# Bias-row mask on ScalarE, output scales on GpSimd, low parts from PSUM

## The diff under test

The mask of the rounded bias row is made by ScalarE, as an activation with the mask as its scale, in place of a GpSimd multiplication. The eight products that make `ash` are made by GpSimd, after the row scales of each group, and `x1` waits for them. For unit 1 (block 0, group B), ScalarE takes the two rounded high parts first, VectorE takes the low parts from PSUM and the high parts, and the full copies come last; TensorE waits for the high parts alone, and for the full copies ahead of the bank's next use.

```diff
--- before.py
+++ after.py
@@ -199,6 +199,7 @@
         w_exp, w_exp2, c_exp = sem("w_exp"), sem("decay_exp"), sem("cond_exp")
         cond_sum = sem("cond_sum")
         kmin_ready, exp_ready = sem("args_ready"), sem("exp_ready")
+        ash_ready, x_split = sem("ash_ready"), sem("x_split")
         ekv_ready, own_ready, forward_done, scaled = sem("ekv_ready"), sem("own_ready"), sem("forward_done"), sem("forward_scaled")
         scans_done, den_ps, num_ps, den_taken = sem("scans_done"), sem("den_psum"), sem("num_psum"), sem("den_taken")
         seed_step, r0_ready, ratio_ready = sem("seed_step"), sem("r0_ready"), sem("ratio_ready")
@@ -257,10 +258,6 @@
             for m in (ident, identb):
                 nc.gpsimd.affine_select(out=m[:], in_=m[:], compare_op=ALU.not_equal, fill=1.0, base=0,
                                         pattern=[[-1, P]], channel_multiplier=1).then_inc(ident_ready, 1)
-            pool.wait_ge(b01hi_ready, 1)
-            pool.wait_ge(ident_ready, 2)
-            nc.gpsimd.tensor_scalar(b01hi[:], b01hi[:].bitcast(F32), ident[0:3, 1:2], None, ALU.mult)\
-                .then_inc(b01_masked, 1)
             pool.wait_ge(b01_masked, 1)
             nc.gpsimd.tensor_tensor(b01r[:], b01hi[:].bitcast(F32), b01in[:], ALU.subtract).then_inc(b01_ready, 1)
             pool.wait_ge(wmax_part, 2)
@@ -280,9 +277,17 @@
                 nc.gpsimd.tensor_tensor(a[:, :, 2], asi[:, ts], a[:, :, 0].bitcast(F32), ALU.subtract).then_inc(rows_ready, 1)
                 nc.gpsimd.tensor_scalar(asx[g][:, ts], amx[g][:, ts], wsc[:, 0:1], None, ALU.mult).then_inc(rows_ready, 1)
 
+            def hidden_scale(n):
+                g, t = divmod(n, GTT)
+                pool.wait_ge(arh_ready, n + 1)
+                nc.gpsimd.tensor_scalar(ash[g][:, t:t + 1], amh[g][:, t:t + 1], wsc[:, 1:2], None, ALU.mult).then_inc(ash_ready, 1)
+
             pool.wait_ge(wrec_ready, 1)
             for b in range(BATCH):
                 row_scales(b)
+                if b % BPG == BPG - 1:
+                    for n in range(b // BPG * GTT, (b // BPG + 1) * GTT):
+                        hidden_scale(n)
 
         @block.scalar
         def _(act):
@@ -404,6 +409,17 @@
             def bias_row_high():
                 act.wait_ge(b01_in, 16)
                 nc.scalar.copy(b01hi[:], b01in[:]).then_inc(b01hi_ready, 1)
+                act.wait_ge(b01hi_ready, 1)
+                act.wait_ge(ident_ready, 2)
+                nc.scalar.activation(b01hi[:], b01hi[:].bitcast(F32), ACT.Copy, scale=ident[0:3, 1:2]).then_inc(b01_masked, 1)
+
+            def x_high(c):
+                act.wait_ge(xt_ps, CK + c + 1)
+                nc.scalar.copy(xt_hi[B][:, c], psum[:, y_bank(B) + c]).then_inc(x_split, 1)
+
+            def x_copy(c):
+                act.wait_ge(xlo_ready, CK + c + 1)
+                nc.scalar.copy(xf[B][:, c], psum[:, y_bank(B) + c]).then_inc(x_ready, 2)
 
             decay_exps()
             exps(0)
@@ -497,8 +513,10 @@
             tanh1(7)
             gelu(0, 7)
             h_high(0, 7)
-            x_full(1, 0)
-            x_full(1, 1)
+            x_high(0)
+            x_high(1)
+            x_copy(0)
+            x_copy(1)
             for u in range(1, UNITS):
                 i, g = divmod(u, 2)
                 chunks = range(4) if u == 1 else (range(2) if g == A else range(2, 4))
@@ -631,7 +649,6 @@
                 step(nc.vector.tensor_reduce(a, pre[:, n % 2], AX_X, ALU.max, apply_absolute_value=True))
                 step(nc.vector.reciprocal(rc, a))
                 nc.vector.tensor_scalar(rc, rc, Q, None, ALU.mult).then_inc(arh_ready, 1)
-                nc.vector.tensor_scalar(ash[g][:, t:t + 1], a, wsc[:, 1:2], None, ALU.mult)
 
             def hidden_clip(n):
                 dve.wait_ge(q16_ready, n + 1)
@@ -643,6 +660,7 @@
                 g, t = divmod(n, GTT)
                 if t == 0:
                     dve.wait_ge(xb2_ready, g + 1)
+                dve.wait_ge(ash_ready, n + 1)
                 dve.wait_ge(y0_ps, n + 1)
                 nc.vector.scalar_tensor_tensor(xt1[:, n], output0_psum, ash[g][:, t:t + 1], xt1[:, n],
                                                ALU.mult, ALU.add).then_inc(x1_ready, 1)
@@ -661,8 +679,13 @@
 
             def x_low(v, c):
                 g = v % 2
-                dve.wait_ge(x_ready, 2 * (CK * v + c + 1))
-                nc.vector.tensor_tensor(xt_lo[g][:, c], xf[g][:, c], xt_hi[g][:, c].bitcast(F32),
+                src = xf[g][:, c]
+                if v == 1:
+                    dve.wait_ge(x_split, c + 1)
+                    src = psum[:, y_bank(B) + c]
+                else:
+                    dve.wait_ge(x_ready, 2 * (CK * v + c + 1))
+                nc.vector.tensor_tensor(xt_lo[g][:, c], src, xt_hi[g][:, c].bitcast(F32),
                                         ALU.subtract).then_inc(xlo_ready, 1)
 
             def h_low(u, m):
@@ -967,6 +990,8 @@
                     for part, x in ((0, xt_hi), (1, xt_hi), (0, xt_lo)):
                         if m == 0 and x is xt_lo:
                             pe.wait_ge(xlo_ready, CK * u + c + 1)
+                        elif m == 0 and part == 0 and u == 1:
+                            pe.wait_ge(x_split, c + 1)
                         elif m == 0 and part == 0:
                             pe.wait_ge(x_ready, 2 * (CK * u + c + 1))
                         mm = nc.tensor.matmul(psum[:, n % 2], w1s[i % 2][:, c, part, m * P:(m + 1) * P], x[g][:, c],
@@ -981,6 +1006,8 @@
                     pe.wait_ge(wlo_ready, 4 * i + 4)
                 if n == 0:
                     pe.wait_ge(ratio_ready, PAIRS)
+                if n == HK:
+                    pe.wait_ge(x_ready, 4 * CK)
                 pe.wait_ge(hlo_ready, n + 1)
                 for c in range(CK):
                     for part, h in ((0, h_hi), (1, h_hi), (0, h_lo)):
```

## The program it belongs to

```python
def bi_wkv(r, k, v, w, u, time_emb):          # k and v are the same tensor here
    tf = sigmoid(sum(time_emb, -1))
    decay = exp(-exp(w)) * (0.5 + 0.5 * tf)
    ek = exp(min(k, 30.0)); ekv = ek * v
    # a forward and a backward scan: a = a * decay + ekv, b = b * decay + ek
    euk = exp(min(u + k, 30.0))
    num = nf + nb - ekv + euk * v
    den = df + db - ek + euk
    return sigmoid(r) * (num / max(den, 1e-8)) * (0.8 + 0.2 * tf)

def ffn0(x, W1, B1, W2, B2):                  # quantised layer
    X1_q, sX1 = quantize_rowwise(x)           # absmax of a row, 127 steps
    W1_q, sW1 = quantize_global(W1)
    X2 = gelu_tanh(X1_q @ W1_q.T * (sX1 * sW1 / 127**2) + B1)
    X2_q, sX2 = quantize_rowwise(X2)
    W2_q, sW2 = quantize_global(W2)
    return X2_q @ W2_q.T * (sX2 * sW2 / 127**2) + B2

def ffn1(x, W1, B1, W2, B2, LN_G, LN_B):      # six blocks, hidden size 1024
    for i in range(6):
        x = gelu(x @ W1[i].T + B1[i]) @ W2[i].T + B2[i] + x
        if i < 5: x = layernorm(x, LN_G[i], LN_B[i])
    return x

x = x + ffn0(bi_wkv(x, side, side, w0, u0, cond), ...)
x = x + ffn1(bi_wkv(x, side, side, w1, u1, cond), ...)
```

## Baseline

| | |
|---|---|
| median of 3 runs | 413.01 us (412.56 to 413.53) |
| profiled execution | 412.84 us, span 411.0 us, mean granted clock 0.974 |
| PE busy | 352.4 us, 86% |
| DVE busy | 297.5 us, 72% |
| ACT busy | 266.4 us, 65% |
| POOL busy | 17.1 us, 4%, 31 instructions |
| chain that ended last | PE 66%, DVE 27%, issue 3%, DMA 3%, ACT 1% |

### One profiled run, no edit

One profiled execution on the slowest core, in us unless ns is written; L12 is line 12 of the kernel. 1 busy time (PEld: TensorE's weight loads), 2 busy tenths in 40 slices (PEclk: granted clock), 3 DMA queues, 4 the chain that ended last, 5 costly groups with the idle time before them and its releaser, 6 DMA issues.

```text
span 411.0 us, 5141 instructions
## 1 busy us (share of the span) xinstructions
PE 352.4 (86%) x1800; PEld 287.4 (70%) x1800; DVE 297.5 (72%) x639; ACT 266.4 (65%) x379; POOL 17.1 (4%) x31
## 2 busy tenths in 40 slices
PE   0008778669899998799999999999999999999995
PEld 0008544557667886688888888888888888888883
DVE  4999999999994684695866668494766759484423
ACT  6358759939899576465774847566684856557441
POOL 1700210010100000000000000000000000000000
PEclk9999959959999999999999999999999999999999
DMA  7700000000330003302011111102011110000101
GB/s 236 306 0 0 2 1 0 2 1 2 102 104 0 0 3 102 102 18 86 2 54 49 53 51 50 53 0 86 18 52 53 51 53 0 1 2 0 53 0 51
DMA packets 7487, 18.47 MB, mean 45 GB/s; under 512 B 803, under 2 KB 4131, under 8 KB 7206
## 3 DMA queue, kind: packets, MB, share of 16 engines
q1 hardware_dynamic: 7168, 17.96, 13.0%
q10 hardware_dynamic: 294, 0.19, 0.3%
HBM read 17.10 MB, written 1.05 MB: 44 GB/s over the span
## 4 chain that ended last, share of the span: by engine, by line
PE 66%; DVE 27%; issue 3%; DMA 3%; ACT 1%; DVEq 0%; SPq 0%; ACTq 0%
PE psum L972 30%; PE psum L987 30%; DVE sums L557 5%; DVE sums L538 2%; PE psum L998 2%; DVE sums L539 2%; PE psum L1011 2%; DMA kt<-k_ch_dram 1%; DVE small L631 1%; DVE xn L570 1%; DMA stage<-w_dram 1%; DVE w1s L660 1%; DVE small L593 1%; DVE xn L568 1%; DVE xn L572 1%
## 5 line engine op out<-in xcount | busy, mean ns | idle before, releaser
L373 ACT ACTIVATE gs<-psum,cols 128x512 f32<-128x512 f32 x96 | 66.1, 689 | 92.2 <-PE psum L972 92.0
L987 PE MATMUL psum<-h_hi,w2s 128*128 128x512 f32 x384 | 118.9, 391 | 3.9 <-DVE h_lo L673 3.9
L972 PE MATMUL psum<-xt_hi,w1s 128*128 128x512 f32 x384 | 120.6, 395 | 0.0
L673 DVE TENSOR_TENSOR h_lo<-gs,h_hi 128x512 fp32r<-128x512 f32 x96 | 66.1, 688 | 45.5 <-ACT h_hi L381 44.1
L987 PEld LDWEIGHTS psum<-h_hi,w2s 128*128 128x128 f32 x384 | 71.6, 188 | 19.4 <-DVE h_lo L673 4.8
L972 PEld LDWEIGHTS psum<-xt_hi,w1s 128*128 128x128 f32 x384 | 70.3, 188 | 13.6 <-issue 0.2
L972 PE MATMUL psum<-xt_lo,w1s 128*128 128x512 f32 x192 | 74.9, 390 | 0.0
L987 PE MATMUL psum<-h_lo,w2s 128*128 128x512 f32 x192 | 74.8, 390 | 0.0
L381 ACT CAST h_hi<-gs 128x512 fp32r<-128x512 f32 x96 | 59.4, 622 | 2.8
L888 PE MATMUL psum<-ident,eu 128*128 128x128 f32 x64 | 16.1, 341 | 39.1 <-DVE sums L557 38.9
L972 PEld LDWEIGHTS psum<-xt_lo,w1s 128*128 128x128 f32 x192 | 36.0, 188 | 7.6
(11 more groups left out here) (112 smaller groups left out, 429.3 us busy)
## 6 DMA issues: line engine op xcount, KB each, us to landing
stage<-w_dram SPq DMA_DIRECT2D x24, 512.0 KB, 3.8
w0raw<-w_dram SPq DMA_DIRECT2D x2, 1024.0 KB, 11.0
kt<-k_ch_dram SPq DMA_DIRECT2D x4, 256.0 KB, 6.0
x_tok<-x_tok_dram SPq DMA_DIRECT2D x1, 1024.0 KB, 8.9
out_dram<-xn SPq DMA_DIRECT2D x8, 128.0 KB, 1.8
condb<-cond_dram ACTq DMA_DIRECT2D x1, 128.0 KB, 5.6
b02b<-b_dram SPq DMA_DIRECT2D x1, 128.0 KB, 8.8
cols<-cols_dram ACTq DMA_DIRECT2D x1, 44.0 KB, 3.0
```

The lines of the kernel that those rows point to most:

```text
L373: nc.scalar.activation(gs[:, n % RING], psum[:, n % 2], ACT.Gelu, bias=col(COL_B1, (u // 2) * HK + m)).then_inc(g_ready, 1)
L673: nc.vector.tensor_tensor(h_lo[:, n % RING], gs[:, n % RING], h_hi[:, n % RING].bitcast(F32), ALU.subtract).then_inc(hlo_ready, 1)
L972: mm = nc.tensor.matmul(psum[:, n % 2], w1s[i % 2][:, c, part, m * P:(m + 1) * P], x[g][:, c], start=(c == 0 and part == 0 and x is xt_hi) ...
L987: mm = nc.tensor.matmul(psum[:, y_bank(g) + c], w2s[i % 2][:, k, part, c * P:(c + 1) * P], h[:, n % RING], start=(k == 0 and part == 0 and ...
```

## On the chip

Faster: a run takes 0.57% less time than it did.

| | before | after |
|---|---|---|
| median of 22 runs each | 413.64 us (412.56 to 415.25) | 411.06 us (409.83 to 414.07) |
| profiled execution | 412.84 us, span 411.0 us | 411.35 us, span 409.5 us |
| DVE busy | 297.5 us | 295.4 us |
| ACT busy | 266.4 us | 267.4 us |
| POOL busy | 17.1 us, 31 instructions | 17.4 us, 38 instructions |

The ratio is 0.9943, 95% interval 0.9925 to 0.9962: of 413.64 us that is 2.4 us less, between 1.6 and 3.1. The pair of profiled executions shows 1.5 us of it. First the page of the changed kernel: spans, busy time and instructions of each engine, and the shares of the chain.

What follows compares the result with a forecast made beforehand. The chain was taken as mostly VectorE until about 109 us, then nearly unbroken TensorE to about 143 us. Mask 0.8 plus output scales 0.6 gave 1.4 us, so 411.6 us; predicted 411.5 us, between 409.4 and 413.0 us.

Steps and rivals of the forecast that it cites:

- passed on nearly whole: VectorE's savings before 109 us, 1.4 us in sum, should move everything behind them forward almost undiminished.
- the output scales: Eight small products moved to GpSimd: 0.12 us of the chain, five or six before 109 us, about 0.6 us saved.
- The head: Start of the kernel, where GpSimd's mask and residue make VectorE operations overrun; 0.8 us saved by moving the mask.
- a gain of 0.8 us: In the head, the 128x16 scaling falls from 0.99 to about 0.2 us with the mask on ScalarE.
- The residue: GpSimd's subtraction on the bias row, some 4 us earlier, holds up another product; its 2.2 us moved, not saved.
- a residue that meets nothing: If the moved residue in the head collides with no VectorE operation, 2 us more go.
- strongest way to a slower time: Residue and eight GpSimd operations hold VectorE longer, by 8 x 0.3 us: 414.0 us; chance of slower 0.09.
- The low parts: Second unit's split saves nothing: low part began at 140.52 us, TensorE came at 142.00 us behind its own matmuls.

## Looking back

### Why the prediction was right

**The main cause.** The kernel became faster by 2.4 us (interval 1.6 to 3.1) mainly because VectorE no longer runs into GpSimd's mask of the bias row. With the mask alone moved to ScalarE the kernel took 412.29 us beside 413.62 us, and in its trace the first scan came 1.32 us sooner after the first product, the same as in the whole change. Little of it was lost behind, as the prediction had it ("passed on nearly whole"): in that trace the scans took 0.16 us longer, the TensorE stretch and the weight reload stayed within 0.01 us, and from the second unit's result to the end every trace took 238.18 to 238.26 us. Most of the rest of the gain is about 0.5 us from the output scales and 0.28 us in the reload, which the prediction did not have.

**The total, too low by 1 us.** The prediction took off 1.4 us, the sum of the mask and the output scales, and named 411.5 us; measured are 2.4 us and 411.06 us. That the time came so close is partly luck: the forecast started from 413.0 us, the median of three executions of the kernel before, and over 22 that median is 413.64 us.

**The head, direction right, size too small.** The prediction put 0.8 us on it, from one held operation, the 128x16 scaling of 0.99 us. Measured is 1.32 us. Its step "a gain of 0.8 us" missed a second held operation beside the same mask: a 128x4 scaling of 0.68 us, where its like takes 0.16 us. 0.82 and 0.52 us are 1.34 us. This term was mis-sized; the mechanism, two engines that exclude each other, stood.

**The residue, moved and not saved, as said.** The prediction left the residue on GpSimd and counted its stall as moved. GpSimd's subtraction still holds VectorE for 2.15 us (2.33 us for a 128x4 scaling that takes 0.18 us once the residue is cut to 8 columns), where it held it for some 2.2 us before. The prediction had it hold up another product; it was a small scaling, and the products beside it kept their 0.68 us. One of them was already running, the next followed without a gap, and it was the residue that waited: 3.48 us instead of 2.36. With the residue cut to 8 of 1024 columns the kernel took 409.34 us and the first scan came another 2.15 us sooner. That is close to the 2 us that the prediction named for a residue that meets nothing, but a residue of full length that meets nothing was not tried.

The Trainium skill, "SBUF — State Buffer", section "Who interferes with whom", says that VectorE and GpSimd share a port pair as an exclusive lock, that a VectorE instruction in a two-port mode takes it, or one with two SBUF inputs against a GpSimd instruction that reads SBUF, and that the one that starts first keeps it for the whole instruction. By that rule the order of starts decides who waits, and the trace agrees for the residue: it waited when it started 0.03 us after a product, and made a product wait, 2.84 us for 0.68, when it started 0.08 us before one. The trace does not agree in two places: the changed kernel's second product started 0.57 us after the residue and still kept its 0.68 us, and in the kernel before the mask let the 128x4 scaling go at 13.61 us and ended only at 15.33 us.

**The output scales, direction right, size a little over.** 0.6 us were forecast, for the five or six of eight small products that lie before 109 us. With the scales alone moved, the stage from the first scan to the TensorE stretch became 0.50 us shorter; in two traces of the whole change it was 0.38 and 0.51 us shorter. The prediction's strongest way to a slower time, GpSimd's small operations each holding VectorE for 0.3 us, did not come: in the trace of the change no VectorE operation beside one of the eight is more than 0.02 us longer than the mean of its kind. It was GpSimd that waited: 0.67 us beside a VectorE operation of 0.69 us, where its next took 0.28 us.

**The low parts, no gain, as said.** The prediction gave the second unit's earlier low parts nothing, because TensorE came to them late, behind its own matmuls. They were ready 0.79 us ahead of TensorE before and 1.54 us ahead after; alone, that part of the change took 413.53 us beside 413.62 us and moved no stage by more than 0.07 us.

**What stays open.** 1.32 and about 0.5 us are 1.8 us. Another 0.28 us comes in the weight reload: the wait for the second block's weights begins 14.05 to 14.06 us behind the second unit's first matmul in all four traces with the scales on GpSimd, and 14.31 to 14.33 us in the four without, where VectorE stands idle for some 0.3 us ahead of one low part. Why was not tried. That makes 2.1 us, inside the interval of 1.6 to 3.1. Single traces show more or less, mostly by how long that wait then lasts: counted from the first product, two traces of the changed kernel are 1.56 and 2.22 us shorter than the first trace of the kernel before, with waits of 5.22 and 4.26 us beside 4.82.

A second trace of the kernel before lost 1.49 us in the scans and 2.27 us in the reload, with TensorE at a granted clock of 0.67 and 0.71 over ten microseconds, where the first trace had 1.00. Both traces of the changed kernel have a lowered clock near the reload too, 0.83 over 160 to 170 us, but their first six slow matmuls ran mostly in time in which TensorE would have waited for VectorE. From the landing of the weights to the end of the second six they took 8.98 and 9.35 us, beside 8.96 us at full clock and 10.23 us in the trace with the loss. The times speak against a loss that merely became rarer: ranked, the 14 fastest of the 22 executions of either kernel differ by 2.3 to 2.7 us place by place; the medians differ by 2.6 us.

### What to carry to other kernels

When an operation on a busy engine takes several times what its like takes, look at what GpSimd does in that moment. Here a GpSimd subtraction of 2.36 us over 3 partitions cost VectorE 2.16 us on 128, a mask of 5.15 us cost it 1.32 us, and GpSimd's own share of 4% says nothing of that. Count every VectorE operation inside the GpSimd operation's span, not the largest one alone. Here the subtraction, moved 4 us forward, met VectorE again and cost the same; the mask, taken off GpSimd, cost nothing more, because ScalarE's second pass of 1.15 us was hidden.

### What the runs showed of the hardware

- Of a GpSimd operation and a VectorE product, the one already running kept its length. A GpSimd subtraction over 3x1024 took 2.36 us when it began ahead of a VectorE product, which then took 2.84 us; it took 3.48 us when it began behind one, and that product and the next, which began 0.57 us later, kept 0.68 us. On 3x8 values the subtraction took 1.33 us there, until 0.08 us behind VectorE's last product.
- Under the mask VectorE was not stopped for the mask's whole length: the 128x4 scaling ended at 13.61 us and the mask at 15.33 us, with operations of normal length between, and only the 128x16 scaling behind them ended with the mask. Why the first was let go early was not tried.
- TensorE's granted clock differed between executions of one kernel in the same stretch, 170 to 180 us: 1.00 in one trace, 0.71 in another. In the second, TensorE had waited 2.43 us and then 1.20 us for VectorE, with six matmuls between, and its next six took 2.93 us instead of 1.66; the granted clock was 0.50 from 170 to 174 us, the level of 1.2 GHz, where 1.00 is that of 2.4 GHz. The first trace had nearly the same waits, 2.71 and 1.20 us, and stayed at 1.00. In the scans it was the same: after a wait of 2.73 us in one trace and 2.72 us in the other, the clock over 70 to 80 us was 1.00 and 0.67. So the waits by themselves don't tell the two apart.
